# Three GCN aggregations in one block with 860 slots each, and the expert choices placed in 16-bit batches

### Which function is being tuned?

```python
# x (6250, 256); 106,250 edges src -> dst, loops among them
xn = layernorm(x)
row, col = src, dst                       # h[dst] is summed into src, scaled by both degrees
norm = rsqrt(deg)[row] * rsqrt(deg)[col]
h = xn
for W, b in ((W1, b1), (W2, b2), (W3, b3)):   # widths 256 -> 512 -> 512 -> 512
    h = relu(segment_sum((h @ W)[col] * norm[:, None], row) + b)
x = x + h @ Wfc + bfc + linear_attention(xn)
y = layernorm(x) * gamma + beta
logits = y @ Wr + br                      # 8 experts
top_vals, top_idx = top_k(logits, 2)
w = softmax(top_vals)
# each expert: gelu(y @ W1[e] + b1[e]) @ W2[e] + b2[e], weighted by w, added to x
```

### What was edited?

The three aggregations and the updates of the uneven case stand in one block. On the even course an engine goes from layer to layer by semaphores alone: the semaphores count on, GpSimd waits for the stores of the layer before, and ScalarE may write the next layer's indices and one-hots ahead. Each layer has 860 slots on the even course (the last step has 12), and the test for it asks for that too. The places of the update's parts within a step are others. The placing leaves 425 columns to the products instead of 435 and 410 to the scatters, in batches of 41 instead of 25. The first 128 slots are decoded before the block, the rest in it on VectorE. The choices are placed in seven batches of 14 columns: VectorE makes a batch's one-hots in 16 bits with two instructions, ScalarE and GpSimd multiply by the row and the tile code, and TensorE does 98 products of 210 columns. ScalarE copies the experts' indices three at a time where GpSimd copied each, and the experts' loop is unrolled by four laps instead of five.

```diff
-STEPS_EVEN = 54
+STEPS_EVEN, SLOTS_EVEN = 54, 860
+EARLY = 128
-BY_PRODUCT = 435
+BY_PRODUCT = 425
...
-    COLS = 25
+    COLS = 41
...
-            placing.finish(dve)
+            placing.sums(dve)
+            placing.finish(dve, 0, EARLY)
...
+            link(dve.tensor_scalar(evenf[:, 0:TILES], evenf[:, 0:TILES], float(SLOTS_EVEN), None, ALU.min))
...
+    def sums(self, dve):
+
+        k, value = self.k, self.k.stage[:, 0:SLOTS]
+        dve.wait_ge(self.s_loaded, 16)
+        dve.wait_ge(self.s_slots, BY_PRODUCT // self.BATCH)
+        for h in range(2):
+            part = value[:, h * HALF:(h + 1) * HALF]
+            self.link(dve, dve.tensor_scalar(part, k.bank[h][:, 0:HALF], 1024.0, None, ALU.mult))
+            self.link(dve, dve.tensor_tensor(part, part, k.bank[2 + h][:, 0:HALF], ALU.add))
+
+    def finish(self, dve, at, end):
+
+        k = self.k
+        slot, row, value = (x[:, at:end] for x in (k.slot_dst, k.slot_row, k.stage))
+        slot = slot.bitcast(I32)
+        self.link(dve, dve.tensor_copy(row, slot))
+        self.link(dve, dve.tensor_tensor(value, value, row, ALU.add))
+        self.link(dve, dve.tensor_copy(slot, value))
+        self.link(dve, dve.tensor_scalar(row.bitcast(I32), slot, 255, None, ALU.bitwise_and))
+        self.link(dve, dve.tensor_copy(row, row.bitcast(I32)))
+        self.link(dve, dve.tensor_scalar(row, row, -1.0, None, ALU.add))
+        self.link(dve, dve.tensor_scalar(slot, slot, 8, None, ALU.logical_shift_right))
+        if end == SLOTS:
+            dve.sem_inc(k.s_decoded, 1)
...
-    pe_does = {0: u.turn1, 4: u.lift, 8: u.turn, 12: u.product} if layer == 0 else {2: u.turn, 8: u.product}
-    dve_does = {6: u.bias, 14: u.finish} if layer == 0 else {10: u.finish}
-    if layer == 2:
-        pe_after = {5: u.turn_rows, 11: u.logit}
-        dve_does.update({11: lambda dve, t, s: u.statistics(dve, t, 0), 12: lambda dve, t, s: u.statistics(dve, t, 1),
-                         14: lambda dve, t, s: u.invert(dve, t), 15: u.normalise})
-        dve_after = {13: u.score}
...
+        now = ({6: u.bias, 14: u.finish}, {12: u.finish},
+               {11: u.finish, 12: lambda dve, t, s: u.statistics(dve, t, 0),
+                13: lambda dve, t, s: u.statistics(dve, t, 1)})[layer]
+        behind = {2: lambda dve, t, s: u.invert(dve, t), 3: u.normalise, 15: u.score} if layer == 2 else {}
...
+        now = ({0: u.turn1, 4: u.lift, 8: u.turn, 12: u.product}, {4: u.turn, 10: u.product},
+               {4: u.turn, 9: u.product})[layer]
+        behind = {6: u.turn_rows, 12: u.logit} if layer == 2 else {}
...
+        if self.layer > 0 and c.even:
+            pool.wait_ge(k.upd[self.layer - 1][10], 16 * TILES)
+        c.over_pairs(pool, step, 2)
...
+            if layer == 0 and isinstance(i, int) and i == EARLY // UNROLL - 1:
+                act.wait_ge(k.s_decoded, 1)
...
+            with pool.If(evenly(k, pool) == 1):
+                for one in layers:
+                    one.gather_all(pool, Course(one.layer, True))
...
+            placing.finish(dve, EARLY, SLOTS)
             with dve.If(evenly(k, dve) == 1):
+                for one in layers:
+                    one.sum_all(dve, Course(one.layer, True))
...
+            for q in range(TILES // AT):
+                s = q % 2
+                reuse(dve, s_row, q)
+                reuse(dve, s_tile, q)
+                dve.tensor_tensor(same[s], number_rows(ETILES), columns(chunk, q, ETILES), ALU.is_equal).then_inc(s_same, 1)
+                reuse(dve, s_mm, q)
+                dve.tensor_tensor(stat[s], number_rows(P), columns(part, q, P), ALU.is_equal).then_inc(s_hot, 1)
...
+            for q in range(TILES // AT):
+                s = q % 2
+                act.wait_ge(s_same, q + 1)
+                reuse(act, s_mm, q)
+                act.activation(move[s][:, :, 0:ETILES], same[s], ACT.Copy, scale=node).then_inc(s_row, 1)
...
+                pool.tensor_tensor(move[s][:, :, ETILES:2 * ETILES], same[s], columns(code, q, ETILES), ALU.mult
+                                   ).then_inc(s_tile, 1)
...
+                for c in range(CB):
+                    mm = pe.matmul(k.bank[2][:, 0:2 * ETILES], stat[s][:, c, :], move[s][:, c, :],
+                                   start=q == 0 and c == 0, stop=q == TILES // AT - 1 and c == CB - 1)
...
-    STEPS_E, L = ETILES // R, 5
+    STEPS_E, L = ETILES // R, 4
...
-                copy(0, i, s)
-                pool.wait_ge(s_ix, count(i, s))
+                pool.wait_ge(s_nodes, j + 1)
...
+            def nodes(j, b):
+
+                if not isinstance(j, int) or j >= 2:
+                    act.wait_ge(s_t1, R * j - R)
+                act.sem_inc(k.s_tick, 1)
+                act.activation(index[0][b].bitcast(I32), k.slot_node[:, bass.ds(R * j, R)].bitcast(I32), ACT.Copy
+                               ).then_inc(s_nodes, 1)
```

More of the change, by code:

```diff
@@ L512, in _ @@
             placing.scatter(pool)
+    return placing
 def rank_edges(k):
@@ L1188, in aggregate, with __init__, slots, gathered @@
[L1188 to L1200, removed]
+class Course:
+    def __init__(self, layer, even):
+        self.even, self.layer, self.steps = even, layer, STEPS_EVEN if even else STEPS
+        self.groups = SLOTS_EVEN if even else GROUPS
+        self.I0, self.G0 = layer * self.steps, layer * self.groups
+        self.H0 = self.G0 // BATCH
+    def slots(self, i):
+        return self.groups - i * UNROLL if isinstance(i, int) and i == self.steps - 1 else UNROLL
+    def gathered(self, i, j):
+        before = self.I0 if j < self.slots(self.steps - 1) else self.layer * (self.steps - 1)
+        return 16 * (before + i + 1)
+    def over(self, eng, step):
+        step(0, None)
+        if self.even:
+            with eng.Fori(1, LAG) as i:
+                step(i, None)
+            step(LAG, 0)
+            with eng.Fori(LAG + 1, self.steps - 1) as i:
+                step(i, i - LAG)
+            step(self.steps - 1, self.steps - 1 - LAG)
+        else:
+            with eng.Fori(1, self.steps - 1) as i:
+                step(i, None)
+            step(self.steps - 1, None)
+    def over_pairs(self, eng, step, first):
+        for i in range(first):
+            step(i, i % 2)
+        with eng.Fori(first // 2, (self.steps - 1) // 2) as q:
+            step(2 * q, 0)
+            step(2 * q + 1, 1)
+        for i in range((self.steps - 1) // 2 * 2, self.steps):
+            step(i, i % 2)
@@ L1201, in aggregate @@
+class Layer:
     BANKS = 4
@@ L1219, in behind @@
[L1219 to L1245, removed]
-                step(self.steps - 1, None)
-        def over_pairs(self, eng, step, first):
-            for i in range(first):
-                step(i, i % 2)
-            with eng.Fori(first // 2, (self.steps - 1) // 2) as q:
-                step(2 * q, 0)
-                step(2 * q + 1, 1)
-            for i in range((self.steps - 1) // 2 * 2, self.steps):
-                step(i, i % 2)
@@ L1258, in index, with __init__ @@
-    def index(p, h):
-        return k.index[:, p * RING + h * half:p * RING + (h + 1) * half]
-    with nc.Block() as block:
+    def __init__(self, k, layer, width):
+        self.k, self.layer, self.width = k, layer, width
+        self.ring = k.work[:, 0:RING * H].rearrange("p (s n) -> p s n", s=RING)
+        self.hot = k.work[:, RING * H:RING * (H + P)].rearrange("p (s n) -> p s n", s=RING)
+        far = k.work[:, RING * (H + P):RING * (H + P) + 2 * BATCH * P].rearrange("p (s b n) -> p s b n", s=2, b=BATCH)
+        self.far = [far[:, s, :, :] for s in range(2)]
+        self.u = Update(k, layer, 1, k.stage, k.bank[self.BANKS:])
+        self.s_index, self.s_hot, self.s_sum, self.s_add = k.agg
@@ new lines, in index, with gather_all, step @@
+    def index(self, p, h):
+        return self.k.index[:, p * RING + h * self.half:p * RING + (h + 1) * self.half]
+    def gather_all(self, pool, c):
+        k = self.k
+        def step(i, p):
+            for h in range(2):
+                if not isinstance(i, int) or i > 0:
+                    pool.wait_ge(self.s_sum, c.G0 + (i - 1) * UNROLL + (h + 1) * self.half)
+                pool.wait_ge(self.s_index, 2 * c.I0 + 2 * i + h + 1)
+                pool.sem_inc(k.s_tick, 1)
+                for j in range(min(self.half, c.slots(i) - h * self.half)):
+                    s = h * self.half + j
+                    pool.indirect_dma_start(
+                        out=self.ring[:, s, 0:self.width], out_offset=None, in_=k.feats[self.layer][:, :],
+                        in_offset=bass.IndirectOffsetOnAxis(ap=self.index(p, h)[:, j:j + 1], axis=0)
+                        ).then_inc(k.agg_got[s], 16)
+        if self.layer > 0 and c.even:
+            pool.wait_ge(k.upd[self.layer - 1][10], 16 * TILES)
+        c.over_pairs(pool, step, 2)
+        pool.sem_inc(k.s_tick, 1)
@@ new lines, in sum_all, with tile_of, add, step @@
+    def sum_all(self, dve, c):
+        k, u, layer = self.k, self.u, self.layer
```

(293 more changed lines are left out.)

346 lines of the change are left out of this document (93 added, 253 removed).

### What did one profiled run look like?

The page is one execution under the profiler, slowest core; times in us unless marked ns, Lnnn a source line. Parts: engine busy times, 40 slices in busy tenths (PEclk is TensorE's granted clock), DMA queues, the critical chain, the costliest instruction groups (busy, mean ns, idle before and its releaser), DMA issues. The chain is left out here.

```text
span 4892.8 us, 77884 instructions
## 1 busy us (share of the span) xinstructions
PE 4001.5 (82%) x13060; PEld 2063.9 (42%) x13061; DVE 2839.8 (58%) x5414; ACT 2132.4 (44%) x5484; POOL 3120.6 (64%) x3452
## 2 busy tenths in 40 slices
PE   3777998877777777788888888788888888689993
PEld 1445444344444444233333333234444444455552
DVE  7999887344444443456666666566666666643334
ACT  1620898444444443344444444345555555112221
POOL 0037775777777776677777777677777777235552
PEclk9665999599999999999999999999999999689997
DMA  2012100433333334677777777677777777411115
GB/s 76 0 37 70 53 0 4 129 115 118 120 118 117 117 118 103 181 220 219 216 220 214 219 219 217 177 216 220 218 217 218 231 239 217 134 37 56 54 53 178
DMA packets 284779, 695.94 MB, mean 142 GB/s; under 512 B 63709, under 2 KB 117915, under 8 KB 284669
## 3 DMA queue, kind: packets, MB, share of 16 engines
q0 software_dynamic: 202592, 593.25, 41.5%
q1 hardware_dynamic: 71280, 90.33, 5.5%
q10 hardware_dynamic: 10796, 11.14, 0.7%
HBM read 629.63 MB, written 65.78 MB: 142 GB/s over the span
## 5 line engine op out<-in xcount | busy, mean ns | idle before, releaser
L1275 POOL DMA_INDIRECT sb_work<-feats,sb_index x2592 | 2462.0, 950 | 909.4 <-issue 744.3
L1296 DVE TENSOR_TENSOR sb_acc<-sb_acc,bank 128x512 f32 (+1 forms) x2592 | 1548.2, 597 | 1383.7 <-PE bank L1346 1011.8
L1346 PE MATMUL bank<-sb_work 128*128 128x512 f32 (+1 forms) x5184 | 2202.6, 562 | 181.0 <-DMA sb_work<-feats,sb_index 155.8
L1346 PEld LDWEIGHTS bank<-sb_work 128*128 128x128 f32 x5184 | 978.8, 203 | 1217.4 <-issue 650.4
L1388 ACT ACTIVATE sb_work<-sb_iota,sb_slot_row 128x128 f32<-128x128 f32 x2592 | 823.6, 388 | 423.6 <-PE bank L1346 417.9
L1391 ACT ACTIVATE sb_work<-sb_work,sb_ones 128x512 f32<-128x512 f32 x648 | 467.7, 722 | 21.0
L810 POOL DMA_INDIRECT slots<-sb_work x400 | 387.9, 970 | 129.8 <-issue 117.0
L1056 PE MATMUL bank<-sb_wts,sb_stage 128*128 128x512 f32 (+1 forms) x1176 | 458.4, 533 | 1.6 <-ACT sb_stage L1025 1.5
L1377 ACT ACTIVATE sb_index<-sb_slot_dst 128x8 int32 (+1 forms) x324 | 65.1, 203 | 860.1 <-PE bank L1346 814.6
L779 PE MATMUL bank<-sb_work 128*128 128x440 f16 x1740 | 338.5, 350 | 34.0 <-DVE sb_work L766 20.9
L1049 PE MATMUL bank<-sb_ident,sb_stage 128*128 128x128 f32 x588 | 109.0, 314 | 258.8 <-ACT sb_stage L1020 258.5
(11 more groups left out here) (247 smaller groups left out, 3124.5 us busy)
## 6 DMA issues: line engine op xcount, KB each, us to landing
sb_work<-feats,sb_index POOLq DMA_INDIRECT x2592, 3.6
feats<-sb_acc SPq DMA_DIRECT2D x98, 256.0 KB, 3.5
sb_work<-results SPq DMA_DIRECT2D x6, 1792.0 KB, 16.8
slots<-sb_work POOLq DMA_INDIRECT x400
feats<-sb_acc SPq DMA_DIRECT2D x1, 6272.0 KB, 23.0
sb_stage<-resid SPq DMA_DIRECT2D x49, 128.0 KB
y_rows<-sb_wts SPq DMA_DIRECT2D x49, 128.0 KB, 3.4
sb_acc<-in_x SPq DMA_DIRECT2D x1, 6144.0 KB
```

The costliest lines, as they stand in the source:

```text
L1275: pool.indirect_dma_start(out=ring[:, s, 0:width], out_offset=None, in_=feats[:, :], in_offset=bass.IndirectOffsetOnAxis(ap=index(p, h)[:, ...
L1296: dve.tensor_tensor(k.acc[:, bass.ds(t, 1), 0:width], k.acc[:, bass.ds(t, 1), 0:width], k.bank[j % BANKS][:, 0:width].rearrange("p (a n) - ...
L1346: pe.matmul(k.bank[j % BANKS][:, 0:width], hot[:, j, :], ring[:, j, 0:width], start=True, stop=True).then_inc(s_sum, 1)
```

### How fast was the old version?

| What | us |
| --- | --- |
| median of the runs | 4889.44 |
| the profiled execution, its own time | 4894.5 |
| its span in the profile | 4892.8 |
| TensorE busy | 4001.5 (82%) |
| GpSimd busy | 3120.6 (64%) |
| VectorE busy | 2839.8 (58%) |
| ScalarE busy | 2132.4 (44%) |
| first and last gather of the aggregations start | 857.5 and 4194.7 |
| TensorE busy from 4400 to 4500, in the experts | 96.22 of 100 |

### What was predicted before the run?

The prediction took GpSimd's gathers to pace the aggregations (3,240 of some 3,340 us) and TensorE to bound placing, choices and experts. Its terms came to 88 us, less a few, giving about 4,806 us, range 4,775 to 4,835.

### Faster or slower?

The edit saved 3.1% of the run time.

The changed kernel takes 4743.26 us (median of four runs, 4737.43 to 4744.44) where the kernel before takes 4888.38 us beside it: a ratio of 0.9692, 95% interval 0.966 to 0.9723, 145 us less.

A forecast was written before the change was run, and what follows sets the result against it.

The forecast's parts named there:

- The step that failed: In the experts' part: TensorE is busy 94 to 96%, so moving index copies from GpSimd to ScalarE buys almost nothing.
- The respread update steps: In the two wide layers: moving the update's steps may recover part of the gaps of about 16 us in each, 8 us.
- The slots: In the three aggregation layers: 860 slots instead of 864 in each, 12 gathers fewer, saving 15 us.
- The choices: Placing the choice of experts: VectorE makes seven batches at 3.5 us each, about 32 us with the drain; 38 us go.
- GpSimd's multiplication: In placing the choices: it had no profile row and was allowed to slow the batches; no size given.
- The start, the placing of the edge slots: Before the aggregations: ten columns leave the products, saving 8 us; decoding only the first 128 slots ahead saves some 4 more.
- The 19 us: In placing the edge slots, before the change: GpSimd's scatter is done 19 us earlier than TensorE's products.
- The seams: At both layer seams and before the choices: barriers, empty update block and late index copy go, about 5 us each, 15 us.
- The few us taken off at the end: Taken back from the total: a few us for more links at the end and a lower TensorE clock after the shorter choices.

### Why was the prediction wrong, and where it was right?

The change saved 145 us and 82 were forecast. The main cause of what was missed is in the experts: GpSimd's index copies, which the prediction called almost worthless to move, were worth 42 us. With the copies alone put back on GpSimd the changed kernel took 4785.7 us instead of 4743.3. The experts' part as a whole, with its new loop and the dropped bounds check, was worth 52 us: with it alone the old kernel took 4836.8 us instead of 4889.0.

- **The step that failed: "TensorE is busy 94 to 96%, so index copies moved from GpSimd to ScalarE buy almost nothing there."** The ends of TensorE's matmuls in the profile are modelled, and their busy share hid room. In 400 us of the experts (busy time of TensorE's matmuls, then of its weight loads, with the records) it went only from 380.0 to 394.4 us, yet the records went from 1515 to 1688, some 18 a tile in both. At the same clock a record took 251 ns of busy time before and 234 after, so part of the time that counted as busy was not work. Before:

```profile
4350.00:4750.00 400.00, 380.02 (x1515) 232.51 (x1513) 148.33 (x336) 103.07 (x168) 207.82 (x337) 1.00 0.17 54
```

  and after:

```profile
4250.00:4650.00 400.00, 394.41 (x1688) 263.55 (x1687) 164.93 (x376) 120.81 (x250) 185.58 (x188) 1.00 0.19 61
```

  The Trainium skill says in Perfetto Trace Analysis, Identifying the Most-Contended Engine, that matmul busy share is not a good measure of how close one is to the roof, because pipelined instructions look smaller in the trace, and names the share of weight loads as one of two better ones. This trace agrees: weight loads were busy 58% of the time before and 66% after, where matmuls stood at 95% and 99%.

- **What paced the experts was a round trip through GpSimd.** GpSimd served one tile in 4.24 us, with 0.3 to 0.5 us to spare before the next result: copy the index (0.2 us), wait 0.88 us for that copy, scatter (1.05 us), copy, wait, gather (1.04 us). A tile's gather could only follow the scatter of an earlier result, so the 2.15 us of copies and waits delayed every gather, and TensorE waited for its rows. The weight loads of the turn show it (groups by line, in 400 us of the experts). Before:

```profile
L1763 PEld LDWEIGHTS bank<-sb_ident,sb_bias 128*128 128x128 f32 x168 | 18.7, 140 | 73.4 <-DMA sb_bias<-y_rows,sb_index 66.0 <-issue 7.0
```

  and after:

```profile
L1880 PEld LDWEIGHTS bank<-sb_ident,sb_bias 128*128 128x128 f32 x186 | 25.6, 140 | 52.9 <-issue 27.8 <-DMA sb_bias<-y_rows,sb_index 24.4
```

  The waits for gathered rows fall from 66.0 us in 84 tiles to 24.4 in 93, and a tile goes from 4.9 to 4.4 us (513.3 and 459.1 us over 105). What could have told it stood in the page of the kernel before: GpSimd idled 95.0 us ahead of its experts' gathers and 93.4 ahead of their scatters, nearly all of it put down to its own index copies. Clock and VectorE aren't the reason: the granted clock is 1.00 in both stretches, and VectorE's three instructions take 402, 691 and 424 ns before and 402, 692 and 424 after. Between the end of an index copy and the start of the transfer that reads it lie 0.81 to 0.90 us, where two transfers without a copy between them are 0.30 us apart. GPSIMD Engine Reference, Instruction dispatch, in the Trainium skill, asks for such a wait: a GpSimd instruction that reads partitions which another of the engine's cores wrote in the instruction before is to wait for that one's semaphore, as if it came from another engine. No run here leaves the wait out.

- **The respread update steps were under-sized: 8 us forecast, about 22 measured.** The change moved the steps of a tile's update to later slots in the two wide layers, and the prediction counted on 8 of the 32 us of gaps that it saw there. With these steps alone put back at their old slots, the changed kernel took 4765.6 us instead of 4743.3. In layer two TensorE stood 108 us (48 times 2.25) at the turn for a ReLU that wasn't ready; two slots later it is ready every time, and GpSimd's late gathers are gone too. The clock went with it in layer three: it was 0.94 of full speed there before and with the old slots, and 0.99 after. In the kernel before, this stretch of layer two shows how pause, clock and late gather follow each other (busy us of matmuls, weight loads, VectorE, ScalarE and GpSimd, with records, then the granted clock):

```profile
2591.00:2593.00 2.00, 1.57 (x4) 0.38 (x2) 1.48 (x3) 1.97 (x6) 1.70 (x2) 1.00 0.75 240
2593.00:2595.00 2.00, 0.00 (x0) 0.00 (x0) 1.40 (x3) 1.92 (x5) 1.39 (x3) 0.92 0.73 240
2595.00:2597.00 2.00, 1.91 (x6) 1.40 (x7) 0.69 (x1) 0.00 (x0) 1.53 (x2) 0.50 0.75 195
```

  TensorE has no record from 2593 to 2595, the granted clock falls to 0.50 (1.2 GHz), and the gather at 2602.4, which waits for TensorE to free a buffer, comes after 1.82 us. The pauses of the next two tiles, at 2615 and 2635 us, leave the clock at 2.4 GHz. So pause and clock both have a share, and sorting the tiles of the kernel before by the clock around their turn divides it. In layer three the gathers were 12.3 us late in all (beyond 0.30 us each) in the 35 tiles where the clock fell, and not at all in the other 13; in layer two 6.5 us in 6 such tiles and 8.6 us in the other 40. Layer three's loss thus went with the clock, and more than half of layer two's came at full speed. This is read from one trace; no run holds the clock and changes the pause. The kernel before with only its experts changed fits it: the same layer three took 1089.1 us at a clock of 0.97, against 1098.2 at 0.94.

- **The slots were right.** Twelve gathers fewer at 1.25 us were to save 15 us; with 864 slots a layer the changed kernel took 15.6 us more.

- **The choices were right in kind and over-sized by some 6 us.** From the start of their placing to the experts' first gather the time fell by 31.9 us, not 38. The batch was priced well (3.5 us from VectorE's rate, 3.53 measured from batch to batch; 28.3 us in all against 32). The mean behind that rate is 2,956 elements over the 50 instructions, not 3,009, which would make 3.56 us. GpSimd's multiplication, which was allowed to slow the batches, did not: VectorE had no idle time. The stage as it was before the change was overcounted: of the 18.0 us of waits ahead of the products, 11.64 lay before the first product and weren't part of the placing, which took 59.7 us.

- **The start, the placing of the edge slots, was right:** 10.7 us for 12. With two batches of products fewer the load of the scattered slots started at 835.6 us instead of 843.2, 7.6 us earlier for the 8 forecast, and from there to the first gather it took 11.2 us instead of 14.3, 3.1 for 4. The 19 us that the prediction read between scatter and products is the way to this load; to the end of the products it was 22.8 (824.25 to 847.07).

- **The seams, from one layer's last gather to what follows, were right in their sum, 16.8 us for 15, and wrong in their parts:** -11.3, -0.4 and -5.1. From the start of the last tile's last update instruction to the next gather the way fell from 11.9 to 3.8 us at the first seam and from 7.7 to 3.8 at the second: without barriers only store and landing are left. But at the second seam the last tile's last update came 3.5 us later after the last gather (21.4 us instead of 18.0): its turn and its last product took 1.12 and 5.78 us instead of 0.66 and 3.70, with a granted clock of 0.84 from the last gather on, and 1.00 before. That its turn comes later in the step may add to it; this wasn't tried.

- **The few us taken off at the end didn't come.** The prediction took some 5 us back for more links at the end and for a lower TensorE clock after the shorter choices. From the experts' last scatter to the end the time stayed (68.1 and 68.5 us), and the clock in the first 40 us of the experts was higher, 0.90 against 0.78; no run shows the lower clock.

Together the measured parts come near the whole: 52 for the experts, 22 for the places, 16 for the slots, 32 for the choices, 17 for the seams and 11 for the start add to 150 us, where the medians are 145 apart. Of the 63 us that the forecast missed, the experts are 52 and the places 14; the other parts nearly cancel.

### What carries over to other kernels?

Don't read room from TensorE's matmul busy share alone: look at what its weight loads wait for, and after a change count its records in equal stretches. An engine that prepares its own indices in line ahead of each transfer pays a round trip each time, here 1.1 us for a 0.2 us copy; let another engine write them ahead, several at a time. And when an engine works through a fixed order, put each dependent step far enough behind its producer that the result is there: moving the update's steps later, the turn by two slots, was worth 22 us here.

### What did the runs show of the hardware that was not expected?

An index copy of 128 values on GpSimd takes 0.18 to 0.22 us, but the transfer that reads it starts 0.81 to 0.91 us after the copy's end; transfers without such a copy follow each other in 0.30 us. The experts' gather without its bounds check took 0.97 to 0.99 us instead of 1.04; the check wasn't tried alone. GpSimd's product of 128x1470 elements in 16 bits took 2.64 us beside 1.68 us for VectorE's comparison of the same shape. VectorE's second instruction of the batch ran beside it at the same rate as the first (2.01 us for 1,792 elements, 1.68 for 1,470).
